# A 16-batch, two-layer attention and expert kernel on eight cores: batch 0's first attention alone, in halves over eight PSUM banks, batch 1's among batch 0's experts

### What does this kernel compute?

```python
def _L0_xcond_ref(q, k, v, tau, delta, Wq, bq, Wk, bk, Wv, bv, Wo, bo):   # H = 16 heads, E = 8
    qh = (q @ Wq.T + bq).reshape(B, L, H, E)
    kh = (k @ Wk.T + bk).reshape(B, S, H, E)
    vh = (v @ Wv.T + bv).reshape(B, S, H, E)
    scores = jnp.einsum('blhe,bshe->bhls', qh, kh)
    scores = scores * tau[:, None, None, :] + delta[:, None, None, :]
    a = jax.nn.softmax(scale * scores, axis=-1)
    out = jnp.einsum('bhls,bshd->blhd', a, vh).reshape(B, L, D)
    return out @ Wo.T + bo

def _L0_ffn_ref(x, Wg, W1, b1, W2, b2):                                   # 8 experts, D_FF = 512
    weights, sel = jax.lax.top_k(xs @ Wg, TOP_K)
    weights = jax.nn.softmax(weights, axis=1)
    h = jax.nn.relu(jnp.einsum('td,edf->etf', xs, W1) + b1[:, None, :])
    out_e = jnp.einsum('etf,efd->etd', h, W2) + b2[:, None, :]
    ...

x = x + _L0_xcond_ref(_layernorm(x), ctx, ctx, tau, delta, ...)
x = x + _L0_ffn_ref(_layernorm(x), ...)
x = x + _L1_xcond_ref(_layernorm(x), ctx, ctx, tau, delta, ...)           # the same form
x = x + _L1_ffn_ref(_layernorm(x), ...)                                   # gelu, softmax gates of the best two
```

### What does the change do?

- Batch 0's first attention (layer 0) is done by itself. Its heads are taken in two halves of two head columns each, the first half in banks 4 to 7 and the second in banks 0 to 3 (`fA`, `fT`, `fB`, `fO`, `fD`); maxima and exponentials are taken for two banks in one instruction. For the first half the unshifted scores are written ahead (`fBq`), and the turned maxima are added in PSUM by a second product.
- Batch 1's first attention comes between batch 0's layer 0 experts.
- The shifts are one line of memory. For layer 0 a product of one row adds them to the keys in PSUM; for layer 1 a transfer writes them into `k_tile`. The repeated `delta` and `base_sb` are gone, and ScalarE evicts the keys.
- The `q` projection is computed once (twice for batch 0, layer 0); one engine reads it for all four head columns. `B` uses one product of 384 columns and one of 128 in place of four of 128 in each quadrant.
- Batch 0's output projection starts from the biases in PSUM (`wob`).
- Transfers are cut and ordered anew: the layer 0 value weights and batch 1's `x` come with the context, in two pieces. GpSimd's `wide_biases` comes later.
- The orders of TensorE, ScalarE and VectorE are new. The order before had 42 `fill` products, 18 of them between the first `A` and the first expert; the new one has 20, all ahead of the first `q`.
- `turned_gates` is on ScalarE, and layer 0's hidden units are divided anew between ScalarE and VectorE.

```diff
-fill:13,7,0 key0:1 fill:1,7,1 key0:0 fill:1,7,2 xT1:0,0 fill:2,7,3 xT1:0,1 q:0,0,0 q:0,0,1 q:0,1,0 q:0,1,1 value:0 A:0,0 rows:0
-fill:4,3,4 A:0,1 mT:0,0,0 mT:0,0,1 fill:6,7,5 B:0,0,0 fill:1,3,6 B:0,0,1 fill:4,3,7 mT:0,1,0 mT:0,1,1 value:1 key1:0 O:0,0,0
-D:0,0,0 D:0,0,1 D:0,0,2 O:0,0,1 D:0,0,3 O:0,0,2 O:0,0,3 B:0,1,0 wo:0,0 fill:2,7,8 O:0,1,0 fill:1,7,9 D:0,1,0 D:0,1,1 O:0,1,1
-D:0,1,2 D:0,1,3 xT2:0,0 O:0,1,2 O:0,1,3 H:0,0,0,0 lg:0,0 H:0,0,0,1 wo:0,1 H:0,0,1,0 Y:0,0,0,0 H:0,0,1,1 Y:0,0,0,1 H:0,0,2,0
-Y:0,0,1,0 H:0,0,2,1 xT2:0,1 H:0,0,3,0 Y:0,0,1,1 lg:0,1 H:0,0,3,1 Y:0,0,2,0 gT:0,0 H:0,0,4,0 Y:0,0,2,1 H:0,0,4,1 Y:0,0,3,0
...
+fill:17,3,0 key0:0 xT1:0,0 fill:3,3,1 q:0,0,1 q:0,0,0 key0:1 fA:0,1 fA:0,0 value:0 fA:1,1 fT:0 fA:1,0 fBq:0 fB:0,0 fT:1 fB:0,1 fD:0,0 fD:0,1
+fB:1,0 fO:0,0 fB:1,1 wob:0,0 fD:0,2 xT1:0,1 fD:1,0 fD:1,1 fD:0,3 fO:1,0 fD:1,2 fD:1,3 fO:0,1 fO:1,1 fO:1,2 fO:0,2 q:0,1,0 fO:0,3
+fO:1,3 key1:0 wo:0,0 rows:0 A:0,1 xT2:0,0 value:1 H:0,0,0,0 lg:0,0 H:0,0,0,1 H:0,0,1,0 mT:0,1,0 mT:0,1,1 Y:0,0,0,0 Y:0,0,0,1
+H:0,0,3,0 B:0,1,0 H:0,0,2,0 H:0,0,2,1 Y:0,0,1,0 O:0,1,0 H:0,0,6,0 D:0,1,0 O:0,1,1 D:0,1,1 H:0,0,1,1 D:0,1,2 D:0,1,3 H:0,0,5,0
+O:0,1,2 O:0,1,3 Y:0,0,1,1 H:0,0,3,1 H:0,0,4,0 Y:0,0,2,0 wo:0,1 Y:0,0,2,1 H:0,0,4,1 Y:0,0,3,0 Y:0,0,3,1 H:0,0,7,0 H:0,0,6,1 gT:0,0
+Y:0,0,4,0 xT2:0,1 Y:0,0,4,1 H:0,0,5,1 H:0,1,0,0 Y:0,0,5,0 gb:0,0 Y:0,0,5,1 H:0,1,1,0 H:0,0,7,1 Y:0,0,6,0 Y:0,0,6,1 Y:0,0,7,0
+Y:0,0,7,1 H:0,1,2,0 H:0,1,1,1 lg:0,1 Y:0,1,1,0 H:0,1,3,0 H:0,1,0,1 Y:0,1,0,0 xT1:1,0 H:0,1,4,0 H:0,1,4,1 q:1,0,0 Y:0,1,1,1 Y:0,1,0,1
...
+    if kind == "wob":
+        return (6,)
+    if kind == "wo" and at == FIRST:
+        return ()
     if kind == "fill":
         return ()
+    if kind in ("fA", "fB"):
+        pair = tuple(4 * (1 - at[0]) + 2 * at[1] + n for n in range(2))
+        return pair if kind == "fA" or at[0] else pair[1:] if at[1] else ()
+    if kind == "fBq":
+        return (4, 5, 6)
+    if kind == "fT":
+        return (0,) if at[0] else (7,)
+    if kind in ("fO", "fD"):
+        return () if at[0] + at[1] else (4 + (kind == "fD"),)
...
+            sp.wait_ge(*read_out(("key1", 0)))
+            for place in range(2):
+                sp.dma_start(k_tile[SHIFT_ROWS[place]:P:HROWS, 1, place, :],
+                             lines[0:1, L_DELTA:L_DELTA + T].broadcast_to([HG, T])).then_inc(in_shift, 16)
...
-            wide_biases(); inverse_deviation(0, 0, 0); inverse_deviation(0, 0, 1); inverse_deviation(0, 1, 0)
+            inverse_deviation(0, 0, 0); inverse_deviation(0, 0, 1); wide_biases(); inverse_deviation(0, 1, 0)
...
                 elif kind == "key0":
                     b, = piece[1:]
-                    pe.wait_ge(in_ctx, 16)
+                    pe.wait_ge(in_ctx[b], 16)
+                    if b == 0:
+                        pe.wait_ge(in_lines, 16)
                     for place in range(2):
-                        last = pe.matmul(bank_of(piece)[:, columns(place)], attn_weight(0, f"k{place}"), ctx_t[:, tokens(b)],
-                                         start=True, stop=True)
+                        at = L_PLACE + place * P
+                        pe.matmul(bank_of(piece)[:, columns(place)], attn_weight(0, f"k{place}"), ctx_t[:, tokens(b)],
+                                  start=True, stop=False)
+                        last = pe.matmul(bank_of(piece)[:, columns(place)], line_sb[0:1, at:at + P],
+                                         line_sb[0:1, L_DELTA + b * P:L_DELTA + (b + 1) * P], start=False, stop=True)
...
+                elif kind == "fA":
+                    half, pair = piece[1:]
+                    for n in range(2):
+                        pe.wait_ge(*read_out(("q", 0, 0, n)) if half else (first_query_step[n], 1))
+                    pe.wait_ge(*read_out(("key0", 0)))
+                    for j in range(2 * half, 2 * half + 2):
+                        for u in range(2 * pair, 2 * pair + 2):
+                            last = pe.matmul(bank[4 * (1 - half) + u][:, columns(j % 2)], q_tile[quadrant(u), 0, j, :],
+                                             k_tile[quadrant(u), 0, HEAD_OF[j], tokens(0)], start=True, stop=True)
+                    last.then_inc(attn_full, 1)
+                elif kind == "fT":
+                    half, = piece[1:]
+                    for pair in range(2):
+                        pe.wait_ge(*read_out(("fA", half, pair)))
+                    for n in range(2):
+                        last = pe.transpose(bank_of(piece)[:, columns(n)], max_slice(0, 2 * half + n), ident)
+                    last.then_inc(attn_full, 1)
+                elif kind == "fBq":
+                    for u in range(HG - 1):
+                        pe.matmul(bank[4 + u][:, 0:2 * P], k_tile[quadrant(u), 0, 0, tokens(0)],
+                                  q_tile[quadrant(u), 0, 0:2, :], start=True, stop=False)
+                elif kind == "fB":
+                    half, pair = piece[1:]
+                    pe.wait_ge(*read_out(("fT", half)))
+                    if half == 0:
+                        if pair:
+                            pe.matmul(bank[7][:, 0:2 * P], k_tile[quadrant(HG - 1), 0, 0, tokens(0)],
+                                      q_tile[quadrant(HG - 1), 0, 0:2, :], start=True, stop=False)
+                        for u in range(2 * pair, 2 * pair + 2):
+                            last = pe.matmul(bank[4 + u][:, 0:2 * P], k_tile[quadrant(u), 0, 0, tokens(0)],
+                                             max_t[quadrant(u), :, :], start=False, stop=True)
+                    else:
+                        for n in range(2):
+                            for u in range(2 * pair, 2 * pair + 2):
+                                last = pe.matmul(bank[u][:, columns(n)], k_tile[quadrant(u), 0, HEAD_OF[2 + n], tokens(0)],
+                                                 q_max[quadrant(u), 0, 2 + n, :], start=True, stop=True)
+                    last.then_inc(attn_full, 1)
+                elif kind in ("fO", "fD"):
+
+                    half, u = piece[1:]
+                    if kind == "fO":
+                        pe.wait_ge(*read_out(("value", 0)))
+                    else:
+                        pe.wait_ge(den_w_ready, 1)
+                    if half == 0:
+                        pe.wait_ge(*read_out(("fBq", 0), 4 + u - u % 2))
+                    else:
+                        pe.wait_ge(*read_out(("fB", 1, u // 2), u - u % 2))
+                    for j in range(2 * half, 2 * half + 2):
+                        at = (HG * u + j) * VW
+                        w = v_sb[:, 0, 0, at:at + VW] if kind == "fO" else den_w[:, u * VW:(u + 1) * VW]
+                        last = pe.matmul(bank_of((kind, 0, 0))[quadrant(j), 0:P], w, probs[:, 0, u, columns(j)],
+                                         start=u == 0, stop=u == HG - 1)
+                    if (half, u) == (1, HG - 1):
+                        last.then_inc(attn_full, 1)
...
                 elif kind == "B":
                     layer, b, half = piece[1:]
-                    split = (layer, b) in SPLIT_B
-                    for ready in (half,) if split else range(2):
+                    for ready in range(2):
                         pe.wait_ge(*read_out(("mT", layer, b, ready)))
-                    for j in range(2 * half, 2 * half + 2) if split else range(UNITS):
+                    for j, width in ((0, HG - 1), (HG - 1, 1)):
                         for u in range(HG):
-                            last = pe.matmul(bank[first_bank(b) + u][:, columns(j)], k_tile[quadrant(u), layer, HEAD_OF[j], tokens(b)],
-                                             q_max[quadrant(u), b, j, :], start=True, stop=True)
+                            last = pe.matmul(bank[first_bank(b) + u][:, j * P:(j + width) * P],
+                                             k_tile[quadrant(u), layer, HEAD_OF[j], tokens(b)],
+                                             q_max[quadrant(u), b, j:j + width, :], start=True, stop=True)
...
+                elif kind == "wob":
+                    pe.wait_ge(bv_ready, LAYERS)
+                    pe.wait_ge(in_attn_w, 16)
+                    pe.matmul(bank_of(piece)[:, 0:P], bv_wide[:, 0, :], attn_weight(0, "o"), start=True, stop=False)
+                    pe.matmul(bank_of(piece)[:, 0:P], ones_sb[0:1, :], line_sb[0:1, R_BO:R_BO + P], start=False, stop=False)
                 elif kind == "wo":
                     layer, b = piece[1:]
-                    pe.wait_ge(*read_out(("O", layer, b, 0)))
-                    pe.matmul(bank_of(piece)[:, 0:P], attn_t[:, b, :], attn_weight(layer, "o"), start=True, stop=True)\
+                    pe.wait_ge(*read_out(sums("O", layer, b)))
+                    pe.matmul(bank_of(piece)[:, 0:P], attn_t[:, b, :], attn_weight(layer, "o"), start=(layer, b) != FIRST, stop=True)\
...
-            act.dma_start(ctx_sb[:, :], ctx_w).then_inc(in_ctx, 16)
-            act.dma_start(delta_sb[:, :], delta).then_inc(in_delta, 16)
```

(131 more changed lines are left out.)

311 lines of the change are left out of this document (162 added, 149 removed).

### What did one profiled run look like?

How to read it: one execution, slowest core, us unless ns; L and a number is a source line. 1 busy time by engine, 2 the same in 40 slices (tenths; PEclk the granted TensorE clock), 3 DMA queues, 4 the chain that set the end, 5 groups by cost and what they waited for, 6 DMA issues and landing times.

```text
span 108.4 us, 2992 instructions; the slowest of 8 cores (103.4 to 108.4 us)
## 1 busy us (share of the span) xinstructions
PE 99.3 (92%) x1157; PEld 90.7 (84%) x1157; DVE 63.3 (58%) x211; ACT 51.2 (47%) x146; POOL 11.8 (11%) x23
## 2 busy tenths in 40 slices
PE   5924999599999999999999999998999999999991
PEld 4603977398679999999999899897998999999990
DVE  5335576534657966778579349677822746642221
ACT  0058610070535432334522492486889556574460
POOL 7920000000020200002000002160000025000000
PEclk9999589959999999999999999999999999999999
DMA  1899999999991000000000000000000000010000
GB/s 51 193 250 327 337 325 343 323 343 342 355 304 47 0 0 0 3 6 0 0 6 0 0 6 0 3 0 0 6 0 6 0 0 0 0 30 0 0 3 24
DMA packets 3487, 9.85 MB, mean 91 GB/s; under 512 B 393, under 2 KB 1170, under 8 KB 3474
## 3 DMA queue, kind: packets, MB, share of 16 engines
q1 hardware_dynamic: 3168, 9.26, 26.5%
q10 hardware_dynamic: 306, 0.40, 1.1%
HBM read 9.53 MB, written 0.13 MB: 89 GB/s over the span
## 4 chain that ended last, share of the span: by engine, by line
PE 85%; DMA 5%; DVE 3%; ACT 2%; issue 2%; ACTq 0%
PE banks L452 28%; PE banks L459 27%; PE banks L382 5%; DMA delta_sb<-delta 5%; PE banks L410 4%; PE banks L399 4%; PE banks L421 4%; PE banks L331 2%; DVE max_cols L655 2%; PE banks L390 2%; ACT base_sb L483 2%; PE banks L373 2%; PE banks L360 2%; PE banks L352 1%; PE banks L428 1%
## 5 line engine op out<-in xcount | busy, mean ns | idle before, releaser
L539 ACT ACTIVATE hidden<-banks,late_sb 128x128 f32<-128x128 f32 x96 | 29.3, 366 | 26.9 <-PE banks L452 26.7
L452 PE MATMUL banks<-xt,w_sb 128*128 128x128 f32 x256 | 38.3, 280 | 0.0
L459 PE MATMUL banks<-w_sb,hidden 128*128 128x128 f32 x256 | 36.4, 276 | 0.0
L452 PEld LDWEIGHTS banks<-xt,w_sb 128*128 128x128 f32 x256 | 33.0, 192 | 1.1 <-issue 0.4
L459 PEld LDWEIGHTS banks<-w_sb,hidden 128*128 128x128 f32 x256 | 32.4, 192 | 0.3 <-issue 0.2
L520 ACT ACTIVATE probs<-banks 128x512 f32<-128x512 f32 x16 | 8.2, 601 | 11.8 <-PE banks L399 11.8
L291 POOL TENSOR_TENSOR rstd<-var_eps,minus_half 128x1 f32<-128x1 f32 x8 | 4.4, 554 | 76.4 <-DVE var_eps L613 76.4
L769 DVE SCALAR_TENSOR_TENSOR second_sb<-banks,gates_wide,second_sb 128x128 f32<-128x128 f32 x16 | 5.6, 348 | 10.4 <-PE banks L459 10.3
L655 DVE TENSOR_REDUCE max_cols<-banks 128x16 f32<-128x2048 f32 x4 | 9.2, 2291 | 3.0 <-PE banks L382 3.0
L754 DVE TENSOR_SCALAR hidden<-banks,late_sb 128x128 f32<-128x128 f32 x32 | 9.8, 345 | 1.4 <-PE banks L452 1.2
L331 PE MATMUL banks<-warm 128*128 128x256 bf16 x39 | 8.2, 336 | 2.4 <-DVE max_cols L655 1.3
(11 more groups left out here) (90 smaller groups left out, 96.2 us busy)
## 6 DMA issues: line engine op xcount, KB each, us to landing
w_sb<-experts SPq DMA_DIRECT2D x16, 512.0 KB, 14.5
attn_w_sb<-attn_w SPq DMA_DIRECT2D x1, 448.0 KB, 6.7
ctx_sb<-ctx_w ACTq DMA_DIRECT2D x1, 256.0 KB, 3.2
delta_sb<-delta ACTq DMA_DIRECT2D x1, 128.0 KB, 5.2
second_sb<-second SPq DMA_DIRECT2D x1, 128.0 KB, 5.0
late_sb<-late SPq DMA_DIRECT2D x1, 76.0 KB, 6.6
early_sb<-early SPq DMA_DIRECT2D x1, 74.0 KB, 2.9
out<-early_sb SPq DMA_DIRECT2D x1, 64.0 KB, 2.8
```

What stands on the lines that cost most here:

```text
L452: last = pe.matmul(bank_of(piece)[:, columns(n)], w_sb[:, layer, e, columns(2 * half + n)], xt2[:, b, :], start=True, stop=True)
L459: last = pe.matmul(y_of(layer, b, e), hidden_of(layer, b, e)[:, c, :], w_sb[:, layer, e, FF + c * P:FF + (c + 1) * P], start=c == 0, stop= ...
L539: ins = act.activation(hidden_of(layer, b, e)[:, c, :], bank_of(piece)[:, columns(n)], (ACT.Relu, ACT.Gelu)[layer], bias=late_sb[:, C_B1 + ...
```

### How fast was the old version?

| | before |
|---|---|
| time, median of 2 runs | 111.07 us (110.86 to 111.28) |
| the profiled execution's own time | 110.13 us |
| its span on the slowest core (core 4) | 108.4 us |
| spans of all cores | 103.4 to 108.4 us |
| mean granted TensorE clock, core 4 / core 3 | 0.969 / 1.000 |
| TensorE matmul busy | 99.3 us, 92% |
| VectorE busy | 63.3 us, 58% |
| ScalarE busy | 51.2 us, 47% |
| GpSimd busy | 11.8 us, 11% |

### What was expected?

TensorE was taken to bound the kernel from the first expert on, a chain before it; 12.3 us earlier - 3.5 - 2 + 1 = 7.8 us gain, so 111.07 - 7.8 = 103.3 us, range 99.5 to 107.5 us.

### Did it help?

Change in run time: +10.2%.

| | before | after |
|---|---|---|
| time, median | 111.26 us (109.8 to 111.8, 10 runs) | 121.96 us (120.7 to 134.2, 11 runs) |
| ratio after / before | | 1.102, 95% interval 1.098 to 1.106 |
| span of the profiled execution | 108.4 us | 120.3 us |
| spans of its cores | 103.4 to 108.4 us | 118.4 to 120.3 us, core 7: 107.8 us |
| TensorE busy by the page | 99.3 us, 92% | 114.1 us, 95% |

A forecast was written before the change was run, and what follows sets the result against it.

The forecast's parts named there:

- The clock term: New waits, with batch 1's softmax among the experts or thin work lowering the granted clock, were put at 2 us lost.
- an unpadded start at a low clock: In the slower case, the unpadded first 20 us run at a clock well below 0.85; slower had chance 0.04.
- the way to a slower kernel: VectorE and ScalarE stop the experts and the unpadded start runs at a low clock: 113.5 us; slower had chance 0.04.
- First scores at 8 us: At the start, taking repeated shifts and key bases off brings the first scores from 12.10 to 8 us, 4 us earlier.
- 12 us from the first scores to the first expert: Moving batch 1's later half, dropping padding and overlapping pieces cuts this stretch from 20.2 us; first expert at 20 us.
- 3.5 us for batch 1's moved work: Batch 1's attention products, moved behind the first expert, cost about 3.5 us of a full TensorE.
- 1 us back for fewer and wider products: Fewer q products, wider B products and late padding give about 1 us back.
- Long stops of the experts by VectorE and ScalarE: Loaded with softmax, router and hidden units in fixed order, both engines stop the experts some 2.3 us at several places.

### Why was the prediction wrong?

The prediction was 103.3 us, faster with a chance of 0.87; the kernel took 121.96 us against 111.26 us.

**The main cause.** The changed kernel runs nearly all of its part ahead of the experts, up to 31 to 33 us, at the lower clock level (1.2 GHz) on seven of eight cores. One core that kept 2.4 GHz ended its span at 107.8 us, the slowest of the same execution at 120.3 us, and the first expert product came at 25.5 us on the one and 38.1 us on the other.

What brings this about are the four products of a single row by which the change adds the shifts to the keys. With full-array products of zeros in their place (this leaves the shifts out of layer 0's keys) the kernel took 110.02 us, 11.9 us less, and in its profile every core reached 2.4 GHz and kept it until the experts. The one-row products stand where the clock has to rise and on both sides of a 1.4 us wait of TensorE (the hole); with them, three cores of the profiled execution did not rise before 33 us, and four fell at the hole.

Two other parts of the change have a share in it. The hole is ScalarE's 1.28 us table load, which now stands ahead of the eviction that `q` waits for. With the load earlier, seven of eight cores stayed at 2.4 GHz and ended at 106.7 to 107.5 us, but the eighth missed the rise and the time was 119.7 us; one execution in four had no such core and took 109.5 us. And the new order of the first attention, in halves, gives a missing clock back late. With full-array products and the hole widened to 4.5 us, seven cores had it back at 14 to 17 us, in a stretch of mostly full-array products ahead of the halves' later pieces, while one that did not get it there waited until 34 us. The kernel before has each attention's scores in one run of 32 instructions over all four quadrants. With the same one-row products added to it, five of its cores missed the rise too, but all had the clock by 16 us, and it took 111.94 us against 111.27 us. No run put the halves alone back, so their share is argued from these two kernels.

The Trainium skill, on its page "TensorE: Matmul & The Clock Gate", section "What's actually happening", says that "the default state is throttled, and activity releases the throttle", and that the window over which this is judged runs freely and does not begin with the kernel. The trace agrees that one program fares differently from core to core: five cores had 2.4 GHz by 5.3 us, four of them lost it at the hole, and three had it not before 33 us. But being busy did not release the throttle here: one core was busy for 22.77 of 23.00 us at 1.2 GHz.

Now the steps of the prediction.

**The clock term: failed.** The prediction put new waits and a lower clock together at 2 us. The clock alone cost 12.5 us between two cores of one execution. It named the earlier kernel's loss (a mean of 0.85 over 22.5 us on its slowest core); but that mean came from two falls of 3 to 4 us, while the changed kernel stayed at 1.2 GHz for 23 us and more, as the products of one row and the new order let it. The prediction did name an unpadded start at a low clock as the way to a slower kernel, at 113.5 us and with a chance of 0.04 for any slower time, and it blamed the missing padding. Padding was not it: the kernel before without 18 padding products took 109.12 us, 1.5% less than with them, and the changed kernel with 18 more took 124.06 us.

**First scores at 8 us: missed.** The prediction had them 4 us earlier. They came at 9.6 us on the core at 2.4 GHz, at 12.7 us on the slowest. Taking the key bases off the start did free the chain, but the table load that had been hidden beside them came to stand on it.

**12 us from the first scores to the first expert: missed even at 2.4 GHz**, where it was 15.9 us. The estimate started from the slowest core before, with 20.2 us; on a core before at 2.4 GHz it is 17.1 us (10.1 to 27.2 us). It took holes and padding out and left the durations of the work alone. But in the new form the work itself is longer. Products by line on the core at 2.4 GHz after, ahead of its first expert, batch 0 alone (columns: busy us, mean ns, idle us before):

```profile
L436 PE MATMUL banks<-k_tile,q_tile 32*128 32x128 f32 x32 | 2.4, 294 | 0.0
L480 PE MATMUL banks<-probs,den_w 128*32 128x128 f32 x32 | 2.3, 279 | 0.0
L480 PE MATMUL banks<-probs,v_sb 128*32 128x128 f32 x32 | 2.1, 280 | 0.0
...
L458 PE MATMUL banks<-max_t,k_tile 32*128 32x256 f32 x8 | 1.7, 387 | 0.0
L463 PE MATMUL banks<-q_max,k_tile 32*128 32x128 f32 x16 | 1.4, 296 | 0.0
...
L448 PE MATMUL banks<-q_tile,k_tile 32*128 32x256 f32 x6 | 0.8, 392 | 0.0
...
L455 PE MATMUL banks<-q_tile,k_tile 32*128 32x256 f32 x2 | 0.7, 426 | 0.0
```

and before, on a core that was at 2.4 GHz as well, for both batches:

```profile
L410 PE MATMUL banks<-probs,v_sb 128*32 128x128 f32 x64 | 2.9, 277 | 0.1
L399 PE MATMUL banks<-q_max,k_tile 32*128 32x128 f32 x64 | 2.6, 289 | 0.2 <-issue 0.2
L421 PE MATMUL banks<-probs,den_w 128*32 128x128 f32 x64 | 2.5, 274 | 0.0
L382 PE MATMUL banks<-k_tile,q_tile 32*128 32x128 f32 x64 | 2.3, 282 | 0.2
```

That is 11.4 us for one batch against 10.3 us for two (in both sums, groups that overlap count twice). Part of it is more work: the first half's shifted scores are made by two products, 3.2 us for the lines L448, L455 and L458, where the second half's (L463) take 1.4 us. For the rest, one instruction lasts as long as ever (294 against 282 ns); what grew is the distance between them, where two quadrants overlap in place of four and pieces are 4 or 8 instructions long. Which of the two weighs more was not tried.

**3.5 us for batch 1's moved work and 1 us back for fewer and wider products: missed by 2.3 us, and waits of 1.3 us beside.** On the two cores at 2.4 GHz the part from the first to the last expert product takes 79.9 us after (25.5 to 105.4 us) and 73.8 us before (27.2 to 101.0 us), 6.1 us more, while it begins only 1.7 us earlier. The difference, 4.4 us, is that of their spans, 107.8 and 103.4 us. Batch 1's moved work is 4.8 us of it, in place of 2.5 us net, by the busy time of the lines (sums and products with the values 8.6 against 5.5 us, second scores 3.4 against 2.3, turned maxima 1.8 against 1.2); TensorE idles 1.75 us there against 0.43 us:

```profile
25.50:105.50 80.00, 78.25 (x865) 72.94 (x863) 47.66 (x163) 44.96 (x141) 6.02 (x7) 1.00 0.09 31
```

```profile
27.20:101.20 74.00, 73.57 (x823) 71.05 (x819) 46.09 (x171) 40.27 (x121) 6.06 (x7) 1.00 0.08 28
```

The first is after, the second before (columns behind the length: busy us of TensorE, its weight loads, VectorE, ScalarE, GpSimd, each with its instructions, then the clock, DMA share and GB/s). The wider products of the second scores gave nothing back. After, then before, one batch:

```profile
78.91 1.15 PE L508 MATMUL banks<-q_max,k_tile 32*128 32x384 f32 x16
79.99 1.16 PE L573 MATMUL banks<-w_sb,hidden 128*128 128x128 f32 x8
```

```profile
54.76 1.17 PE L399 MATMUL banks<-q_max,k_tile 32*128 32x128 f32 x32
55.86 0.71 PE L459 MATMUL banks<-w_sb,hidden 128*128 128x128 f32 x4
```

Sixteen instructions take 1.08 us and thirty-two took 1.10 us, from their start to the next piece's, for the same columns in all.

**Long stops of the experts by VectorE and ScalarE**, the other half of the way to a slower kernel that the prediction named, did not come: TensorE's longest wait among the experts is 0.4 us on a core at 2.4 GHz.

So without the clock's fall the change would have been a draw: the kernel with full-array products took 110.02 us, 0.995 of before (0.990 to 0.999). At equal clock the new form is the slower one, by the 4.4 us above; it draws level there because all its cores keep 2.4 GHz (107.6 to 108.9 us in the profile), while most cores of the kernel before lose it for some us (103.4 to 108.4 us), and the slowest counts.

What stays open: whether it is the one row itself or the 0.2 us more that each such product takes up that keeps the clock from rising, and how much the halves alone do to hold it down. No run here parts these.

### What carries over to other kernels?

Look at what form the products have at the start and around each hole, not only at whether TensorE is busy: the engine was busy for 22.77 of 23.00 us at half its clock. Adding a bias by a one-row product is not free, neither in time (0.4 us each here, twice a full-array product) nor for the clock; add it where an engine evicts anyway, as the kernel before did, or have dense full-array work follow it. Cutting work into halves to shorten a chain pays only if the pieces' own durations are re-read for the new form, and a table load moves to whatever ScalarE does first, so give it something to do early.

### What did the runs show of the hardware that was not expected?

- Four one-row products and a 1.4 us hole decide about 23 us of clock; with the same hole among full-array products all cores of the profiled execution ended within 107.6 to 108.9 us.
- A one-row product takes no less time than a full one (321 against 300 ns a recorded instruction). At 2.4 GHz the next full product started 0.41 us after a one-row one, and 0.23 us after a full one of the same columns. The Trainium skill's page "TensorE: Matmul & The Clock Gate", section "Why this matters for your kernels", says that a single product of 32 rows takes as long as one of 128; the trace agrees for one row by these durations, and adds the time around it.
- The record of the granted clock does not show the lower level with which a core begins. Three cores with 1.000 in the profile ran at half of that for 31 us and more; the spacing of equal products (1.23 against 0.71 us for eight of the scores) tells it.
- A lost clock came back in a stretch of mostly full-array products. Of eight cores whose widened hole ended between 10.5 and 11.7 us, seven had it back at 14 to 17 us; the one whose hole ended last, 0.2 us behind the next, had it back at 34 us.
